# Second graph layer: attention tiles as mask times the larger of two factors, in place of sign steps with split values

### What is the reference?

```python
x_proj = jnp.einsum('bnd,hdf->bhnf', x, W)
e_src = jnp.einsum('bhnf,hf->bhn', x_proj, a_src)
e_dst = jnp.einsum('bhnf,hf->bhn', x_proj, a_dst)
e = jax.nn.leaky_relu(e_src[..., :, None] + e_dst[..., None, :], ALPHA)
beta = jax.nn.softplus(beta_tilde)
e = e + (beta * jnp.log(prior + EPS))[:, None, :, :]
neg_inf = jnp.finfo(e.dtype).min
e = jnp.where(adj[None, None, :, :] > 0, e, neg_inf)
attn = jax.nn.softmax(e, axis=-1)
h = jnp.einsum('bhij,bhjf->bhif', attn, x_proj)
h = h.transpose(0, 2, 1, 3).reshape(B, N, D)
return h @ W_out.T
```

### What does the change do?

In the second layer the projections of the 8 heads' row terms and column terms are made first, 8 partitions by 1024. ScalarE turns the row terms into a factor per node (`gam8`), and SyncE's DMA queue copies each head's row from SBUF to all 128 partitions (`gam`, 512 KB of writes a head, 8 heads a batch, 4 slots). VectorE makes 44 of the 64 tiles as fp32 `max(row factor, column factor) * mask`. For the other 20, ScalarE does `relu(row - column)` and then adds the column factor, and GpSimd multiplies by the mask. TensorE multiplies each tile by fp32 values scaled by their column factor (16 of them and 16 columns of the factor itself, for the sum), two heads and two halves of the nodes in four groups of 32 output partitions; results are turned back by transposes and divided by the sum. Splits, sign tiles, the product with the mask for all neighbours, and the mixing on GpSimd go.

```diff
+VEC_JTS = [(0, 1, 2, 3, 4, 5), (0, 1, 2, 3, 4), (0, 1, 2, 3, 4, 5), (0, 1, 2, 3, 4)]
+GPS_JTS = [(6, 7), (5, 6, 7), (6, 7), (5, 6, 7)]
...
+        gam = arena[:, 0, :].rearrange("p (s n) -> p s n", n=N)
+        vf1 = arena[:, 1, 0:NT * H1 * 32].rearrange("p (t h f) -> p t h f", h=H1, f=32)
+        gam8 = arena[0:H1, 1, NT * H1 * 32:NT * H1 * 32 + N]
+        ctx1 = arena[:, 1, NT * H1 * 32 + N:NT * HALF].rearrange("p (s n) -> p s n", n=HALF)
+        made1 = maps[:, 0:4, :]
+        cut1 = maps[:, 4:8, :]
...
+                sp.wait_ge(gam8_ready.sem, gam8_ready.at(b, 1))
+                for h in range(H1):
+                    if h >= 4:
+                        sp.wait_ge(pv1.sem, pv1.at(b, 5 * NT * (h // 2 - 1)))
+                    gam_in[h % 4].by(sp.dma_start(gam[:, h % 4, :], gam8[h:h + 1, :].unsqueeze(1).broadcast_to([1, P, N])), 16)
...
-                split_low(H1, F1, r1, v1[:, :, :, :], 0, POOL_SPLIT)
...
-                    mixed.by(gp.tensor_tensor(ta, ta, tb, ALU.add))
...
+                for n in range(GPS_BEFORE[4]):
+                    jt = [j for g in GPS_JTS for j in g][n]
+                    for e in range(2):
+                        t = cut1[:, 2 * (n % 2) + e, :]
+                        gp.wait_ge(lifted1.sem, lifted1.at(b, 2 * n + e + 1))
+                        cut1_ready.by(gp.tensor_tensor(t, t, mask_t[:, jt, :], ALU.mult))
...
-                rows(0, 0, sbc[:, 0, :])
-                signs(0, range(4), sbc[:, 0, :], H1, 0)
+                act.wait_ge(bias1_ready.sem, bias1_ready.at(b, 1))
+                act.wait_ge(rows_ps.sem, rows_ps.at(b, 2))
+                capped1.by(act.activation(gam8.rearrange("p (a n) -> p a n", a=2), ps[0:H1, 4:6, :], ACT.Relu,
+                                          bias=bias1[0:H1, 0:1], scale=SLOPE - 1.0))
+                act.wait_ge(capped1.sem, capped1.at(b, 1))
+                gam8_ready.by(act.activation(gam8, gam8, ACT.Exp, bias=bias3[0:H1, 1:2], scale=-1.0))
-                signs(0, range(4, ACT_TILES), sbc[:, 0, :], H1, 0)
-                for h in range(1, H1):
-                    rows(h, 2 * (h % 2), sbc[:, h % 2, :])
-                    signs(h, range(ACT_TILES), sbc[:, h % 2, :], H1, h)
+                weights.by(act.activation(ew[:, 1, :, :], arg[:, 1, :, :], ACT.Exp, bias=cols[:, 1:2],
+                                          scale=SLOPE - 1.0))
+                weights.by(act.activation(vf1[:, :, :, DH1:32],
+                                          arg[:, 0, :, :].unsqueeze(3).broadcast_to([P, NT, H1, 32 - DH1]), ACT.Exp,
+                                          bias=cols[:, 0:1]))
+                act.wait_ge(weights.sem, weights.at(b, 1))
+                minus_q.by(act.mul(ew[:, 0, :, :], ew[:, 1, :, :], -1.0))
+                act.wait_ge(minus_q.sem, minus_q.at(b, 1))
+                def out1(p):
+                    act.wait_ge(pv1.sem, pv1.at(b, 5 * NT * (p + 1)))
+                    if p >= 2:
+                        act.wait_ge(turned1.sem, turned1.at(b, p - 1))
+                    ctx1_out.by(act.copy(ctx1[:, p % 2, :], ps[:, 4 + p % 2, :]))
+                for p in range(H1 // 2):
+                    for k, jt in enumerate(GPS_JTS[p]):
+                        n = GPS_BEFORE[p] + k
+                        if n >= 2:
+                            act.wait_ge(pv1.sem, pv1.at(b, 5 * GPS_AT[n - 2] + 5))
+                        for e in range(2):
+                            h = 2 * p + e
+                            if k == 0:
+                                act.wait_ge(gam_in[h % 4].sem, gam_in[h % 4].at(b, 16 * (h // 4 + 1)))
+                            over1.by(act.activation(cut1[:, 2 * (n % 2) + e, :], gam[:, h % 4, :], ACT.Relu,
+                                                    bias=ew[:, 0, jt, h:h + 1]))
+                        for e in range(2):
+                            h = 2 * p + e
+                            t = cut1[:, 2 * (n % 2) + e, :]
+                            act.wait_ge(over1.sem, over1.at(b, 2 * n + e + 1))
+                            lifted1.by(act.activation(t, t, ACT.Identity, bias=ew[:, 1, jt, h:h + 1]))
+                        if p and k == 0:
+                            out1(p - 1)
+                out1(H1 // 2 - 1)
...
+                def factors1():
+                    ve.wait_ge(rows_ps.sem, rows_ps.at(b, 1))
+                    link(ve.tensor_reduce(dmc[0:H1, :], ps[0:H1, 6:8, :], AX.XY, ALU.max))
+                    bias1_ready.by(ve.tensor_scalar(bias1[0:H1, 0:1], dmc[0:H1, 0:1], SLOPE - 1.0, GTOP, ALU.mult,
+                                                    ALU.add))
+                    top_diag.by(ve.tensor_scalar(dmdiag[0:H1, :], ident[0:H1, 0:H1], dmc[0:H1, 0:1], None,
+                    ve.wait_ge(lin_ps.sem, lin_ps.at(b, IN1_PS + 1))
+                    gat_out_of_psum(H1, v1, D + 2 * H1)
+                    ve.wait_ge(lin_out.sem, lin_out.at(b, 1))
+                    ve.wait_ge(top_ps.sem, top_ps.at(b, 1))
+                    link(ve.tensor_tensor(arg[:, 0, :, :], sd[:, :, H1:2 * H1],
+                                          ps[:, 3, 0:H1].unsqueeze(1).broadcast_to([P, NT, H1]), ALU.subtract))
+                    args_ready.by(ve.tensor_scalar(arg[:, 1, :, :], arg[:, 0, :, :], -FAR, None, ALU.max))
+                    ve.wait_ge(csum_ps.sem, csum_ps.at(b, 1))
+                    csum_out.by(ve.tensor_copy(csum[0:1, :].rearrange("p (h f) -> p h f", f=32)[:, :, 0:DH1],
+                                               ps[0:1, 0, 0:D].rearrange("p (h f) -> p h f", f=DH1)))
+                    ve.wait_ge(weights.sem, weights.at(b, 2))
+                    vf1_ready.by(ve.tensor_tensor(vf1[:, :, :, 0:DH1],
+                                                  v1[:, :, :].rearrange("p t (h f) -> p t h f", h=H1),
+                                                  vf1[:, :, :, DH1:32], ALU.mult))
...
-                gat_weights(H1, 0)
-                split_high(H1, F1, r1, v1[:, :, :, :], 0)
-                split_rest(H1, F1, r1, v1[:, :, :, :])
-                def g_sums():
-                    steps(h, h, sbc[:, h % 2, :])
-                        g_sums()
-                        t_sums(h - 1)
+                factors1()
+                def scaled1(p):
+                    ve.wait_ge(turned1.sem, turned1.at(b, p + 1))
+                    acc = ps[:, 6 + p % 2, :].rearrange("p (k a e f) -> p a k e f", k=HT, a=2, e=2)
+                    rd = rden[:, 0:4 * HT].rearrange("p (a k e) -> p a k e", a=2, e=2)
+                    link(ve.reciprocal(rd, acc[:, :, :, :, DH1]))
+                    out = bufc[:, :, :].rearrange("p (a k) (h f) -> p a k h f", a=2, f=DH1)
+                    for a in range(2):
+                        ins = ve.tensor_tensor(out[:, a, :, 2 * p:2 * p + 2, :], acc[:, a, :, :, 0:DH1],
+                                               rd[:, a, :, :].unsqueeze(3).broadcast_to([P, HT, 2, DH1]), ALU.mult)
+                    hn1_ready.by(ins)
+                for p in range(H1 // 2):
+                    for k, jt in enumerate(VEC_JTS[p]):
+                        n = VEC_BEFORE[p] + k
+                        if n >= 2:
+                            ve.wait_ge(pv1.sem, pv1.at(b, 5 * VEC_AT[n - 2] + 5))
+                        for e in range(2):
+                            h = 2 * p + e
+                            if k == 0:
+                                ve.wait_ge(gam_in[h % 4].sem, gam_in[h % 4].at(b, 16 * (h // 4 + 1)))
+                            made1_ready.by(ve.scalar_tensor_tensor(
+                                made1[:, 2 * (n % 2) + e, :], gam[:, h % 4, :], ew[:, 1, jt, h:h + 1],
+                                mask_t[:, jt, :], ALU.max, ALU.mult))
+                        if p and k == 3:
+                            scaled1(p - 1)
+                scaled1(H1 // 2 - 1)
...
-                lin_ps.by(rows_of(hT, w1cat[:, :], 0, D + 2 * H1, 3, turned_out(1)))
+                turned_out(1)(0)
+                turned_out(1)(1)
+                for u in range(2):
+                    for half in range(2):
+                        ins = pe.matmul(ps[0:H1, 6 - 2 * u + half, :], w1cat[:, D + H1 * (1 - u):D + H1 * (2 - u)],
+                                        hT[:, half * HALF:(half + 1) * HALF], start=True, stop=True)
+                    rows_ps.by(ins)
+                lin_ps.by(rows_of(hT, w1cat[:, :], 0, D + 2 * H1, 3))
+                def s_rows(n, cat, at, bank):
+                    rows_ps.by(project(bank, cat[:, at:at + 1].broadcast_to([P, P])))
+                pe.wait_ge(top_diag.sem, top_diag.at(b, 1))
+                top_ps.by(pe.matmul(ps[:, 3, 0:H1], ones[0:H1, 0:P], dmdiag[0:H1, :], start=True, stop=True))
-                s_rows(0, w1cat, D, 0)
-                s_rows(1, w1cat, D + 1, 2)
-                top_across(H1, 0)
+                    ins = pe.matmul(ps[0:1, 0, 0:D], ones[:, 0:1], v1[:, t, :], start=(t == 0), stop=(t == NT - 1))
+                def turn1(p):
```

(202 more changed lines are left out.)

89 lines of the change are left out of this document (15 added, 74 removed).

### What did one profiled run look like?

One profiled execution on the slowest core, in us unless ns is written; L12 is line 12 of the kernel. 1 busy time (PEld: TensorE's weight loads), 2 busy tenths in 40 slices (PEclk: granted clock), 3 DMA queues, 4 the chain that ended last, 5 costly groups with the idle time before them and its releaser, 6 DMA issues.

```text
span 3802.9 us, 53767 instructions
## 1 busy us (share of the span) xinstructions
PE 2761.0 (73%) x16837; PEld 1267.0 (33%) x16837; DVE 2525.2 (66%) x7028; ACT 1649.7 (43%) x1861; POOL 764.5 (20%) x626
## 2 busy tenths in 40 slices
PE   2766967679676787678776687866978569685696
PEld 1142342423424234242242423333333333323334
DVE  4776566855668556676567765777657766667664
ACT  1463524635245353364433544335544445344352
POOL 0331013300133001430023301233012320123200
PEclk8887978879788898888988888887988779898698
DMA  3001010010100101001010010100101000010000
GB/s 91 18 4 31 5 45 6 1 34 1 45 6 1 34 1 45 6 1 34 1 45 6 4 32 1 45 6 10 26 1 46 6 16 20 1 45 1 21 14 6
DMA packets 64725, 72.57 MB, mean 19 GB/s; under 512 B 18672, under 2 KB 37744, under 8 KB 64432
## 3 DMA queue, kind: packets, MB, share of 16 engines
q1 hardware_dynamic: 64432, 68.95, 7.6%
HBM read 10.03 MB, written 4.19 MB: 4 GB/s over the span
## 4 chain that ended last, share of the span: by engine, by line
issue 55%; DVE 14%; PE 13%; POOL 9%; ACT 4%; SPq 4%; DMA 0%; DVEq 0%; POOLq 0%; ACTq 0%
SPq L335 4%; DVE maps L926 3%; PE ps L1242 2%; PE ps L1212 2%; PE ps L1256 2%; ACT maps L561 2%; PE ps L1193 2%; PE ps L1202 1%; POOL rstd L405 1%; DVE maps L1101 1%; PE ps L1309 1%; DVE maps L896 1%; POOL arena L460 1%; POOL arena L457 1%; POOL arena L461 1%
## 5 line engine op out<-in xcount | busy, mean ns | idle before, releaser
L1023 DVE CUSTOM_DVE_ANT_0 junk<-ps,block_n 128x512 bf16<-128x512 f32 x1024 | 664.9, 685 | 373.4 <-issue 368.3
L594 ACT ACTIVATE maps<-ps 128x1024 f32<-128x1024 f32 x512 | 522.8, 1024 | 428.6 <-PE ps L1381 426.6
L1360 PE MATMUL ps<-arena 96*128 96x512 bf16 x1024 | 426.3, 420 | 107.6 <-DMA arena<-ones_b 80.7
L548 ACT ACTIVATE parts<-maps,sd 128x1024 bf16<-128x1024 f32 x384 | 412.2, 1138 | 210.4 <-DVE maps L896 204.5
L926 DVE SCALAR_TENSOR_TENSOR maps<-ps,limit_t 128x1024 f32<-128x1024 f32 x256 | 307.7, 1202 | 190.0 <-PE ps L1242 189.8
L405 POOL TENSOR_TENSOR rstd<-mv,neg_half 128x4 f32<-128x4 f32 x96 | 95.7, 1011 | 1627.8 <-DVE mv L772 1627.8
L1379 PE MATMUL ps<-arena 97*128 97x512 bf16 x1024 | 400.2, 391 | 19.1 <-ACT arena L584 18.2
L561 ACT ACTIVATE maps<-maps 128x1024 f32<-128x1024 f32 x256 | 270.6, 1057 | 306.4 <-DVE maps L926 306.4
L1381 PE MATMUL ps<-block_t,neg_ident_b 128*128 128x512 bf16 x1024 | 398.6, 389 | 0.0
L1242 PE MATMUL ps<-arena 128*128 128x512 bf16 (+1 forms) x1024 | 302.7, 425 | 84.4 <-DMA arena<-parts 84.3
L1324 PE MATMUL ps<-arena,maps 128*128 128x102 bf16 x4096 | 253.9, 216 | 112.2 <-DVE maps L899 62.1
(11 more groups left out here) (227 smaller groups left out, 4120.7 us busy)
## 6 DMA issues: line engine op xcount, KB each, us to landing
arena<-parts SPq DMA_DIRECT2D x192, 128.0 KB, 2.4
arena<-parts SPq DMA_DIRECT2D x768, 32.0 KB, 2.0
maps<-in_adj SPq DMA_DIRECT2D x1, 4096.0 KB, 12.8
xin<-in_x SPq DMA_DIRECT2D x8, 512.0 KB, 4.0
arena<-parts SPq DMA_DIRECT2D x64, 64.0 KB, 2.0
out_x<-xr SPq DMA_DIRECT2D x8, 512.0 KB, 3.3
wqkv<-in_L_gnn_w_qkv SPq DMA_DIRECT2D x1, 192.0 KB, 5.0
ffn<-in_L_gnn_w SPq DMA_DIRECT2D x2, 64.0 KB, 3.6
```

The lines of the kernel that those rows point to most:

```text
L548: sign_ready.by(act.activation(sign[:, k % 4, :], src, ACT.Sign, bias=sd[:, jt, nh + h:nh + h + 1]))
L594: p2_ready.by(act.activation(maps[:, n % 4, :].rearrange("p (a n) -> p a n", a=2), ps[:, 2 * (n % 2):2 * (n % 2) + 2, :], ACT.Exp))
L1023: nat_used.by(ve.tensor_tensor_reduce(junk[:, n % 3, :], ps[:, 6 + n % 2, :], block_n[:, it, half * HALF:(half + 1) * HALF], 1.0, -3.0e38, ...
L1360: nat_ps.by(pe.matmul(ps[:, 6 + n % 2, :], stq[0:K2, h, it * P:(it + 1) * P], stk[0:K2, h, half * HALF:(half + 1) * HALF], start=True, sto ...
```

### How fast was the old version?

| what | value |
|---|---|
| time, median of 3 (range) | 3806.13 us (3805.41 to 3807.65) |
| profiled execution: time, span | 3804.66 us, 3802.9 us |
| busy: PE, DVE, ACT, POOL | 2761.0, 2525.2, 1649.7, 764.5 us |
| batch 0, 198.1 to 223.6 us (values split): DVE, POOL, ACT busy | 18.55, 10.08, 5.69 us |
| batch 0, 240 to 302 us (steps of the 8 heads): DVE, ACT, PE, POOL busy | 56.74, 46.31, 43.72, 28.12 us |
| granted TensorE clock in those two stretches | 0.75, 0.84 |
| L1202, one fp32 projection, 2 x 512 columns | 1.95 to 3.44 us |
| L616, L619, ScalarE, 128x1024 fp32 | 1.10, 1.15 us |
| a load of 512 KB from HBM, issue to landing | 4.0 us |

### What happened to the run time?

Change in run time: +20.1%.

The changed kernel takes 4572.23 us (median), 1.201 times the time before (95% interval 1.1995 to 1.2025). That is 766 us more, or 96 us in each of the 8 batches. It lies outside the stated range, on the slower side that was forecast. In batch 0 the result of the second layer is turned at 400.5 us, where before it was at 302.7. Eight times these 97.8 us are 783 us, so the whole loss lies in this layer.

A forecast was written before the change was run, and what follows sets the result against it. VectorE's and GpSimd's tile times, added as 96 us, plus 3 and 3.5 us, end the second layer near 315 us, 12 us later. Over 8 batches that is +100 us, less some 15: 3885 us, range 3720 to 3970.

The forecast's parts named there:

- 3806 plus 100, less 15: Whole kernel: time before, plus 100 us over 8 batches, less some 15 us for possibly more even sharing with a bf16 mask.
- the transfer of two heads' rows: Second layer, before the first new tile: copying two heads' rows, put at 4 to 5 us from the 512 KB load.
- the sum: Second layer from the first tile at 213 us: 96 us of tiles, plus 3 and 3.5 us, ending near 315 us.
- The rest of the way to the first tile: Second layer's start: four narrow projections (about 4 us), copies out of PSUM, two ScalarE passes of 1.1 us.
- Adding VectorE and GpSimd: Second layer's tiles: VectorE's 56 us and GpSimd's 47 us added, not overlapped: (56 + 47) / 1.07 = 96 us.
- two tiles of the fourth layer: Earlier trace: beside GpSimd, two VectorE tiles took 6.35 us, not 2.54; GpSimd's pair 5.88, not 4.7.
- 96 plus 3: Second layer's tile stage: 96 us for VectorE's and GpSimd's tiles together, plus 3 us for dividing.
- the 2.35 that the sum used: Second layer: time in us of each GpSimd mask tile alone; 20 of them make 47 us.
- what follows the last tile: Second layer's end: the last pair's multiply, copy and transposes, 3.5 us.
- The rival the prediction named: Second layer: VectorE and GpSimd hardly disturb each other, layer ends near 276 us, kernel about 3600 us; faster given 0.29.

### Why was the prediction wrong?

The direction was forecast, but the time was not: 4572.2 us, where 3885 us with a range of 3720 to 3970 was forecast. The terms of the forecast (3806 plus 100, less 15) come to 3891 us, and the 6 us between change nothing.

**The main cause.** The eight rows of factors lie in one SBUF partition each, and a DMA from one partition to all 128 moves its 512 KB in 19.2 us, about 27 GB/s. Eight in a row took 153.6 us in batch 0, where all 64 tiles keep VectorE busy for 77 us when it makes them all. A copy landed 40.2 us after issue (median), waits behind others included, and over the 8 batches VectorE sat idle for 679.2 us ahead of its tiles, all of it until a copy landed. With the rows written once to HBM and broadcast from there, nothing else changed, a copy landed 4.7 us after issue and the kernel took 3996.7 us: 575.5 of the 766 us of loss were gone. With as many bytes read from an SBUF tile of 128 partitions, whose values are not the factors, a copy landed in 3.7 us and the kernel took 3968.2 us. So it is neither broadcasting as such, nor the writes, nor a transfer within SBUF, but reading one SBUF partition (128 times over; no run reads one without repeating it).

**The step that failed.** The prediction sized the transfer of two heads' rows at 4 to 5 us, "estimated from the 512 KB load". That load goes from HBM to 128 partitions. The bytes were alike and the sources were not. The term was 40.8 us in batch 0 (210.0 to 250.9), and, worse, it stood in the sum once, for the first pair, as if the other six rows were always there in time. They set the pace to 363.6 us. The rest of the way to the first tile was sized about right: it was forecast for 213 us, and came at 211.1 when the copies read 128 partitions and at 216.1 with the rows from HBM.

**Adding VectorE and GpSimd was right where they run side by side; that the sum fitted was partly luck.** The prediction read from two tiles of the fourth layer that a VectorE instruction with two SBUF inputs and a GpSimd one beside it take nearly the sum of their times. Here one of each takes 3.1 us; alone they take 1.28 and 2.1 us, together 3.38. The Trainium skill says of this, in "SBUF — State Buffer", section "Who interferes with whom", that a VectorE instruction with two SBUF inputs contends with a GpSimd instruction that reads SBUF; the trace agrees. With rows from HBM, VectorE's part ran from 216.1 to 309.6, 93.5 us, where 96 plus 3 were forecast. But only 78.2 us of it are its tiles, slowed ones included; 13.5 us are waits for TensorE, 12.0 of them behind a tile of GpSimd for which TensorE itself waited, and the sum had no such wait. Nor did all of GpSimd's tiles run beside VectorE's, as the sum had it, and one of them alone took 2.1 us, not the 2.35 that the sum used. Putting all 64 tiles on VectorE then brought 3996.7 down to 3793.0 us.

**The end of the layer was under-sized, and a wait in its middle was left out.** The prediction gave 3.5 us to what follows the last tile. With rows from HBM it was 17.9 us from VectorE's last tile, at 309.6 in batch 0, to the transposes of the layer's result at 327.5, and 5.1 us when GpSimd had no tiles. Tiles are made in pairs, one for each of two heads, and a group of two heads has eight pairs. The slots for GpSimd's tiles hold two pairs and TensorE takes the pairs in order, VectorE's first. So where a group has three pairs for GpSimd, the third is begun only when the first has been used: four passes of ScalarE and two GpSimd tiles then stand nearly alone on the path. That happens twice a batch. At the end of the layer it costs 96 us over the 8 batches (143.1 us from VectorE's last tile to the result with GpSimd's tiles, 46.7 without). In the middle it is most of the 97 us by which VectorE's idle time ahead of its tiles grew (137.6 us with GpSimd's tiles, 40.9 without); in batch 0 it was one wait of 12.0 us.

**The rival the prediction named** (the engines hardly disturb each other, 3600 us) did not happen in any run. The strongest way to a much larger loss, a slow transfer, was not weighed at all, and so the range ended 602 us below the measured time.

The 766 us then split, in the order in which they were removed, into 575.5 for reading one partition (72 us a batch), and 203.7 for the tiles on ScalarE and GpSimd (25 us a batch). What is left is 13 us below the time before, 0.996 of it: the form itself, mask times max in fp32, is worth next to nothing here. In batch 0 its result is turned at 300.9 us, where before it was at 302.7. The share of the two costs depends on the order: with the slow transfers in place, taking the GpSimd tiles away gave 101 us, not 204.

Not tried: a copy that reads one SBUF partition once, without repeating it; whether two rows that lie in partitions far apart can be copied at once at twice the rate, and whether slots for a third pair of GpSimd's tiles would remove the tail and the wait in the middle.

### What carries over to other kernels?

Size a transfer by its narrower side: take a measured duration only from a transfer that reads and writes as many partitions as the new one, and multiply it by how many stand in one queue before the last consumer. A row that all partitions need is better written to HBM once and broadcast from there, here 4.7 us from issue to landing in place of 40.2 for 512 KB. Before splitting elementwise tiles between VectorE and GpSimd, look for a place in the trace where both run with two SBUF operands: if one of each takes nearly the sum of both, the split may move no work off VectorE. Here it moved none, and only added waits.

### What did the runs show of the hardware that was not expected?

- Sixteen DMA engines counted as 92.1% busy while they moved some 27 GB/s; copies of the same size that read 128 partitions ran at about 400 GB/s:

```profile
DMA  0699999000000000000000000000000008990000
GB/s 0 270 399 403 407 407 381 0 0 0 0 18 0 0 0 0 0 0 0 0 0 0 0 0 0 0 0 0 0 0 0 0 0 345 416 368 13 0 0 0
```

  That is the start of a batch in the run with 128 source partitions (208 to 245 us). So the busy share alone does not tell a fast transfer from a slow one.
- The granted TensorE clock of the tile stage (231.6 to 400.5 us of the changed kernel) was 0.56 of full speed, against 0.84 in the step stage before, and 0.68 with rows from HBM and no GpSimd tiles. In these stages TensorE mostly waits for tiles. With the slow copies and no GpSimd tiles, its eight instructions for a pair of tiles took 1.94 us at the lower of its two levels (251 to 259 us, granted clock 0.50) and 1.06 at the higher (260.9 to 262.1 us, 1.00). At the end of the layer it shows: with rows from HBM and no GpSimd tiles, the way from VectorE's last tile to the result took 5.1 us in batch 0 (granted clock 0.83) and 6.6 in batch 2 (0.50).
